# Spreading the first pair of dt and dx of run one by fp32 products on TensorE, and moving z, the next xi and the convolution behind the first scans

## The chip, the cores and the metric

The kernel runs on all 8 cores of one Trainium2 chip. Each core takes 4 of the 32 batch items, and no core talks to another. The metric is the device time of the slowest core in microseconds. Within a core, five engines work side by side, each through its own queue in order: TensorE (PE), VectorE (DVE), ScalarE (ACT), GpSimd (POOL), and SyncE (SP), whose queue issues every DMA. Semaphores tie them together.

## The reference, cut to what matters

The input of 32 images goes through an attention over 4 by 4 pixel blocks, a two-direction state-space layer, and a mixture of experts:

```
h = tok(x)                                   # attention
h = h + attn(layernorm(h))                   # forward scan, norm, flip, backward scan, convolution
h = h + ffn(layernorm(h))                    # 16 experts, the best 2
```

The change is within the state-space layer, whose core is

```
xi = silu(x @ win_x + b);  z = x @ win_z + b
proj = xi @ wx + b
dt = softplus(proj[:128] + dt_bias);  B, C = the rest of proj
h[p,n] = h[p,n] * exp(dt[p] * A[p,n]) + dt[p] * xi[p] * B[n]      # over time
y[p]   = sum_n h[p,n] * C[n] + D[p] * xi[p];   out = (y * silu(z)) @ wo
```

with 8 heads of 16 rows p each and 16 states n. Beside it a depthwise convolution of width 3 along time with gelu is added to the output.

## The kernel before, in words

**Tiling.** A core works in four runs of the state-space layer: forward on batch half 0, forward on half 1, backward on half 0, backward on half 1 (`RUNS`). In the code they are r = 0 to 3; "run one" of the title is r = 0. One run has 512 columns (two sequences of 256 steps). A tile of 128 partitions is 8 heads by 16 states, and k = 0 to 15 counts the 16 rows of a head. So a run has 16 scans of 128x512, done in 8 pairs.

**One pair.** For each pair DVE multiplies the spread dx by B (`inject`, L1258), and then scans (`scan`, L1266) with the decay factors. The scan's states go to POOL, which multiplies them by C (L1197), and PE sums them over n (`sum_states`, L852).

**Spreading.** dt and dx = dt * xi exist as tiles of 128 rows (p by head). Each scan needs one row per head repeated over 16 states. For dt, SP writes the tile to DRAM (`save_dt`, L1450) and reads it back pair by pair into one of four landing places, each 512 KB (`land_dt`, L1461). ACT then takes the exponential (`decay`, L1091). For dx, the tile is split into three bf16 parts, high, middle and low, by ACT and DVE or POOL in turns (`split`, L1074 and L1078, `part_rest` L999, `part_low` L1003). PE spreads them into four PSUM banks (`spread_dx`). The first two pairs take three bf16 products per k straight from the parts (L829). The other six take one product per k from `rows`, where the three parts have been stacked by three SBUF to SBUF DMAs (`stack_dx`, L1470).

**Order.** Each engine's queue is written out by hand. In run r, after pair k, the tables `PE_AT`, `ACT_AT`, `DVE_AT` and `POOL_AT` say which side work of the next run stands there. Ahead of run 0 stand these, engine by engine:

- PE: the dt product of xi (in `first`), then in `rest` centre(1), b, c, variance(1), z of run 0, xi and z of run 1 (the eight records at L806), then the twelve bf16 products of pairs 0 and 1.
- ACT: silu of xi, softplus, square(1), `split(0)` (b, high part, c, middle part), the inverse root of half 1, then the decays from pair 0 on.
- DVE: dt, dx, the rest, the low part, `scale(1)` (the normalised x of half 1, L1248), the three instructions of the convolution (L1279, L1282, L1285), then inject and scan of pair 0.
- SP: save dt, land pairs 0 and 1, stack dx, land pairs 2 to 7. Pair i of a run (n = 16r + 2i) is issued once the decay of scan n - 6 is done, when its landing place is free.

In run 0 ACT switches its table after the decays of pair 2, does silu of z and of the next xi, and switches back (L1151 to L1156). After pair 3 comes the softplus of run 1 (L1051 to L1059), and POOL then adds dt of run 1 (L988) for `save_dt(1)`.

Of the kernel before, what the change touches and what calls it, by code (L numbers as in the profile page):

```python
# [43 lines left out]
LANDINGS, DECAYS, STATES, HIDDENS, ACTS = 8, 8, 16, 4, 4  # L44
PAIRS = N // 2
PIECES = [(k, 2) for k in range(0, N - 2, 2)] + [(N - 2, 1), (N - 1, 1)]
PICKS = HALVES * T // 128


PE_AT = [  # L50
    {"skip": 0, "dtp": 1, "b": 2, "c": 2},
    {"skip": 1, "out": 0, "variance": 0, "xi": 1, "dtp": 2, "b": 3, "c": 3},
# [9 lines left out]
DVE_AT = [  # L62
    {},
    {"gated": 0, "scale": 1},
# [34 lines left out]
class Core:  # L99


    def __init__(self, nc):
        self.nc = nc
        self.sems = {}
        self.weights_in = nc.alloc_semaphore("weights_in")
        self.out_written = nc.alloc_semaphore("out_written")
        self.pack = nc.alloc_sbuf_tensor("pack", [128, PACKED], F32)
        self.bsel = nc.alloc_sbuf_tensor("bsel", [128, 4 * 128], F16)
        self.rsel = nc.alloc_sbuf_tensor("rsel", [96, 4 * 128], BF16)
        self.psel = nc.alloc_sbuf_tensor("psel", [128, 4 * 128], BF16)  # L110
        self.wq = nc.alloc_sbuf_tensor("wq_folded", [128, 128], F32)
        self.wk = nc.alloc_sbuf_tensor("wk_folded", [128, 128], F32)
        self.wv = nc.alloc_sbuf_tensor("wv_folded", [128, 128], F32)
        self.cols = nc.alloc_sbuf_tensor("cols", [128, 16], F32)
        self.neg_a = nc.alloc_sbuf_tensor("neg_a", [128, 2 * SP], F32)
        self.h = nc.alloc_sbuf_tensor("h", [128, COLS], F32)
        self.x = nc.alloc_sbuf_tensor("x_norm", [128, COLS], F32)
        self.wo_centred = nc.alloc_sbuf_tensor("wo_centred", [128, C], F32)
        self.w_raw = nc.alloc_sbuf_tensor("w_raw", [128, 2 * EXPERTS * HID], F32)
        self.ident = nc.alloc_sbuf_tensor("ident", [128, 128], F32)  # L120
        self.w3 = nc.alloc_sbuf_tensor("w3", [128, EXPERTS * C], F32)
        self.arena_words = 39200
        self.arena = nc.alloc_sbuf_tensor("arena", [128, self.arena_words], F32)
        self.psum = nc.alloc_psum_tensor("psum", [128, 8 * BANK], F32)
        self.used = 0
# [30 lines left out]

def attention_and_tower(core, xin, params, bsel, rsel, psel, weights, out):

# [49 lines left out]
    with nc.Block() as block:  # L208
        @block.sync
        def _(sp):  # L210
# [9 lines left out]
            sp.dma_start(core.rsel[:, :], rsel).then_inc(S("late_params_in"), 16)  # L220
            sp.dma_start(core.psel[:, :], psel).then_inc(S("late_params_in"), 16)
            for kept, source in zip((core.w_raw, core.ident, core.w3), weights):
                sp.dma_start(kept[:, :], source).then_inc(core.weights_in, 16)
# [41 lines left out]
        def _(act):  # L265
# [85 lines left out]
            base(0)  # L351
            act.wait_ge(S("late_params_in"), 64)
            act.activation(core.neg_a[:, 0:SP], p("f_alog"), ACT.Exp)
# [5 lines left out]
        def _(dve):  # L359
# [35 lines left out]
            def fold_late():  # L395

                dve.wait_ge(S("late_params_in"), 64)
                for i, d in enumerate("fb"):
# [142 lines left out]
        def _(pe):  # L541
# [23 lines left out]
            def fold_late():  # L565
                pe.wait_ge(S("late_params_in"), 64)
                pe.wait_ge(S("q_scaled"), STEPS)
# [211 lines left out]
def tower_tensor(pe, core, t, S):  # L779
# [36 lines left out]
    def spread_dx(r, i):  # L816

        for k in (2 * i, 2 * i + 1):
            n = SP * r + k
            j, m = divmod(k, 4)  # L820
            if k == 0:
                pe.wait_ge(S("dx_part"), 3 * (r + 1))
            if k == 4:
                pe.wait_ge(S("dx_rows"), 48 * (r + 1))
            if n >= 4:
                pe.wait_ge(S("scan"), n - 3)
            if k < 4:
                for part in range(3):
                    mm = pe.matmul(wide(t.dx_bank, n, 1), core.psel[:, 128 * k:128 * k + 128], t.parts[part],  # L829
                                   start=(part == 0), stop=(part == 2))  # L830
                mm.then_inc(S("dx_mm"), 1)
                continue
            pe.matmul(wide(t.dx_bank, n, 1), core.rsel[:, 128 * j:128 * j + 128],  # L833
                      t.rows[r % 2][0:96, m * WIDE:(m + 1) * WIDE], start=True, stop=True).then_inc(S("dx_mm"), 1)

    def skip(r):
# [80 lines left out]

    def rest():
        centre(1)
        project_xi(0, "b")  # L920
        project_xi(0, "c")
        variance(1)
        project_in(0, "z")
        project_in(1, "xi")
        project_in(1, "z")
        for r in range(4):
            at = PE_AT[r]
            if r == 0:
                spread_dx(0, 0)
                spread_dx(0, 1)  # L930
            if r > 0:
# [51 lines left out]
def tower_chain(engine, t, S):  # L983
# [6 lines left out]
    def times_xi(r):  # L990
        engine.wait_ge(S("dt"), r + 1)
        engine.wait_ge(S("xi"), r + 1)
        if r >= 1:
            engine.wait_ge(S("dx_part"), 3 * r)
        engine.tensor_tensor(t.dx, t.dt, t.xi[r % 2], ALU.mult).then_inc(S("dx"), 1)

# [11 lines left out]
def tower_scalar(act, core, t, S):  # L1008
# [36 lines left out]
    def softplus(r):  # L1045
# [23 lines left out]
    def part_high(r):  # L1069
        act.wait_ge(S("dx"), r + 1)  # L1070
        if r >= 1:
            act.wait_ge(S("dx_rows"), 48 * r)
            act.wait_ge(S("dx_mm"), SP * (r - 1) + 4)
        act.activation(t.parts[0], t.dx, ACT.Copy).then_inc(S("dx_part"), 1)  # L1074

    def part_middle(r):
        act.wait_ge(S("dx_rest"), r + 1)
        act.activation(t.parts[1], t.rest, ACT.Copy).then_inc(S("dx_part"), 1)  # L1078

    def decay(r, i):  # L1080

        for k in (2 * i, 2 * i + 1):
            n = SP * r + k
            if k % 2 == 0:
                act.wait_ge(S(f"dt_in{n % LANDINGS}"), 16 * (n // LANDINGS + 1))
            if n >= DECAYS:
                act.wait_ge(S("scan"), n - DECAYS + 1)
            if n == 0:
                act.wait_ge(S("starts"), 1)
            at = SP * (r // 2) + 4 * (k % 4) + k // 4  # L1090
# [46 lines left out]
    act.preload_act_table_set("natural_log_exp_and_others")  # L1137
    softplus(0)
    square(1)
    split(0)  # L1140
    inverse_root(1)
    for r in range(4):
        for k in range(PAIRS):
            decay(r, k)
            at = ACT_AT[r]
# [90 lines left out]
def tower_vector(dve, core, t, S):  # L1236
# [149 lines left out]
    def rest():  # L1386
# [3 lines left out]
        part_low(0)  # L1390
        scale(1)
        convolve()
        for r in range(4):
            at = DVE_AT[r]
            for k in range(PAIRS):
                inject(r, k)
                for piece, w in PIECES:
                    if piece // 2 == k:
                        scan(r, piece, w)
                if k == at.get("gated"):  # L1400
                    gated(r - 1)
# [43 lines left out]
def tower_sync(sp, core, t, S, out):  # L1445
# [6 lines left out]
    def land_dt(r, i):  # L1452

        n = SP * r + 2 * i
        j, m = divmod(2 * i, 4)
        if i == 0:
            sp.wait_ge(S("dt_saved"), 16 * (r + 1))
# [15 lines left out]
    for r in range(4):  # L1473
        save_dt(r)
        land_dt(r, 0)
        land_dt(r, 1)
        stack_dx(r)
        for i in range(2, PAIRS):
            land_dt(r, i)
# [28 lines left out]

def program(nc, xin, params, bsel, rsel, psel, ident, wmoe, w3, out):
    core = Core(nc)  # L1510
    with core.stage():
        attention_and_tower(core, xin, params, bsel, rsel, psel, (wmoe, ident, w3), out)

# [101 lines left out]
```

## Time and profile before

| what | value |
|---|---|
| time, median of 3 runs | 313.32 us (312.85 to 314.25) |
| the profiled execution's own time | 315.48 us |
| its span, first to last instruction, slowest core (core 7) | 313.4 us |
| spans of cores 0 to 7 | 309.8, 309.5, 301.6, 305.6, 303.6, 308.7, 309.4, 313.4 us |
| mean granted TensorE clock, cores 0 to 7 | 0.832, 0.832, 0.839, 0.852, 0.846, 0.838, 0.805, 0.818 |
| busy in the span: PE, DVE, ACT, POOL | 68%, 69%, 48%, 51% |

The span leaves out what lies before the first instruction and after the last, some 2 us. On core 7 the attention lasts until about 93 us, run 0 from there to about 134 us, run 1 to 166 us, run 2 to 200 us, run 3 to 241 us, and the experts to the end. A row gives the start of an instruction, its duration, engine and line, what it writes and reads, and in brackets how long its engine had sat idle before it and on whom it had waited.

### The profile page before, as it was taken

Reading aid. Unit: us, or ns where it says so; the run is one execution under the profiler, and the core shown is the slowest. Engines: PE = TensorE matmul, PEld = TensorE weight load, DVE = VectorE, ACT = ScalarE, POOL = GpSimd, SP = SyncE. Lnnn points to the kernel's source line nnn. Section 1 sums busy time; section 2 is a strip of 40 time slices with the busy share of each in tenths; the row PEclk is TensorE's granted clock in tenths of the full one; section 3 lists DMA queues with packets and bytes.
Section 4 is the critical chain, followed back from the end, with each engine's and each line's share of the span. In section 5 each row is a group of like instructions: output and inputs, shape, how many; then the busy total and the mean of one; then the engine's idle time right before and its main releaser. Section 6 shows DMA issues by size and latency. Waiting matters only on the chain.

```text
span 313.4 us, 2632 instructions; the slowest of 8 cores (301.6 to 313.4 us)
## 1 busy us (share of the span) xinstructions
PE 212.0 (68%) x804; PEld 74.2 (24%) x804; DVE 215.9 (69%) x233; ACT 149.1 (48%) x220; POOL 160.3 (51%) x100
## 2 busy tenths in 40 slices
PE   0098996963557467578748794749336697499993
PEld 0072342421225212115102330113001142133331
DVE  0646639789886779996997799876997237344442
ACT  1511593433375388845943677436302175233330
POOL 0027014005110266983599439989746335478882
PEclk9999999998599857695967687585555789599999
DMA  6999100000003995797069903994000653054510
GB/s 133 339 284 341 47 0 0 1 0 1 0 2 69 225 238 120 160 227 201 0 159 206 241 15 81 187 245 109 0 0 12 236 161 134 5 185 152 178 40 17
DMA packets 11857, 37.22 MB, mean 119 GB/s; under 512 B 1316, under 2 KB 3652, under 8 KB 11588
## 3 DMA queue, kind: packets, MB, share of 16 engines
q1 hardware_dynamic: 11844, 37.06, 45.5%
q8 instruction: 6, 0.10, 0.1%
q14 instruction: 7, 0.06, 0.1%
HBM read 34.11 MB, written 1.38 MB: 113 GB/s over the span
## 4 chain that ended last, share of the span: by engine, by line
PE 28%; DVE 27%; DMA 15%; issue 11%; ACT 10%; POOL 6%; SPq 1%; POOLq 0%; DVEq 0%; ACTq 0%
DMA arena<-dt_rows 11%; PE psum L599 5%; DVE arena L1266 5%; PE psum L903 5%; DVE psum L1258 4%; PE psum L894 4%; PE psum L895 3%; DMA arena<-in_xin 3%; POOL arena L1197 3%; DVE arena L458 3%; DVE arena L419 2%; PE psum L547 2%; ACT arena L1091 2%; PE psum L796 2%; DVE arena L450 2%
## 5 line engine op out<-in xcount | busy, mean ns | idle before, releaser
L1197 POOL TENSOR_TENSOR arena<-arena 128x1024 f32<-128x1024 f32 (+1 forms) x36 | 75.5, 2110 | 45.3 <-DVE arena L1266 43.9
L1266 DVE TENSOR_TENSOR_SCAN arena<-arena,psum 128x1024 f32<-128x1024 f32 (+1 forms) x36 | 73.3, 2047 | 7.7 <-ACT arena L1091 3.0
L1091 ACT ACTIVATE arena<-arena,neg_a 128x510 f32<-128x510 f32 x64 | 41.9, 709 | 31.9 <-DMA arena<-dt_rows 30.1
L1213 POOL TENSOR_TENSOR arena<-arena 128x512 f32<-128x512 f32 x32 | 40.3, 1266 | 24.9 <-ACT arena L1122 19.3
L1377 DVE TENSOR_TENSOR arena<-psum,arena 128x512 f32<-128x512 f32 x32 | 22.1, 691 | 34.6 <-POOL arena L1213 31.9
L1258 DVE TENSOR_TENSOR psum<-psum,arena 128x1024 f32<-128x1024 f32 x32 | 38.9, 1215 | 2.7 <-PE psum L829 2.6
L833 PE MATMUL psum<-arena,rsel 96*128 96x512 bf16 x48 | 20.0, 508 | 22.8 <-DVE arena L1266 18.6
L1122 ACT ACTIVATE arena<-psum 128x512 f32<-128x512 f32 x32 | 18.9, 596 | 30.2 <-PE psum L895 30.1
L852 PE MATMUL psum<-arena,pack 128*32 128x512 f32 x128 | 25.2, 871 | 11.8 <-POOL arena L1197 11.8
L894 PE MATMUL psum<-arena 128*128 128x512 f16 x64 | 26.7, 417 | 2.5 <-DVE arena L1266 2.5
L895 PE MATMUL psum<-arena 128*128 128x512 f16 x64 | 26.4, 412 | 0.0
L903 PE MATMUL psum<-arena,w 128*64 128x256 f32 x128 | 21.2, 414 | 0.9 <-DVE arena L1377 0.9
L829 PE MATMUL psum<-arena,psel 128*128 128x512 bf16 x48 | 15.4, 473 | 6.1 <-POOL arena L1003 3.3
L250 POOL TENSOR_TENSOR arena<-arena 128x1024 f32<-128x1024 f32 x2 | 4.7, 2355 | 27.4 <-ACT arena L328 27.4
L599 PE MATMUL psum<-arena,wk_folded 128*128 128x512 f32 x32 | 15.6, 626 | 3.3 <-DVE arena L433 3.3
L814 PE MATMUL psum<-arena,pack 128*128 128x512 f32 x24 | 14.0, 690 | 3.2 <-ACT arena L1034 3.1
L599 PE MATMUL psum<-arena,wv_folded 128*128 128x512 f32 x32 | 15.1, 605 | 1.2 <-ACT arena L307 0.7
L234 POOL TENSOR_TENSOR arena<-arena 128x2048 f32<-128x2048 f32 x1 | 4.5, 4516 | 21.0 <-DMA arena<-in_xin 21.0
L307 ACT ACTIVATE arena<-psum 128x1024 f32<-128x1024 f32 x8 | 8.2, 1022 | 13.9 <-PE psum L599 13.9
L833 PEld LDWEIGHTS psum<-arena,rsel 96*128 96x128 bf16 x48 | 3.7, 109 | 42.0 <-DVE arena L1266 28.3
L806 PE MATMUL psum<-x_norm,pack 128*128 128x256 f32 x32 | 10.3, 472 | 3.2 <-DVE x_norm L1248 3.2
L555 PE MATMUL psum<-arena,pack 128*128 128x128 f32 x6 | 1.6, 448 | 15.5 <-DVE arena L380 15.5
(171 smaller groups left out, 333.5 us busy)
## 6 DMA issues: line engine op xcount, KB each, us to landing
arena<-dt_rows SPq DMA_DIRECT2D x32, 512.0 KB, 8.5
arena<-d_rows SPq DMA_DIRECT2D x16, 512.0 KB, 3.8
arena<-in_xin SPq DMA_DIRECT2D x8, 512.0 KB, 11.1
w_raw<-in_wmoe SPq DMA_DIRECT2D x1, 2048.0 KB, 21.9
arena<-arena SPq DMA_DIRECT2D x12, 128.0 KB, 7.8
pack<-in_params SPq DMA_DIRECT2D x1, 1178.0 KB, 17.0
dt_rows<-arena SPq DMA_DIRECT2D x4, 256.0 KB, 2.0
w<-in_w SPq DMA_DIRECT2D x1, 512.0 KB, 21.5
```

The lines of the kernel that those rows point to most:

```text
L599: mm = pe.matmul(dst[:, b * BANK:(b + 1) * BANK], weights, source[:, b * BANK:(b + 1) * BANK], start=True, stop=True)
L833: pe.matmul(wide(t.dx_bank, n, 1), core.rsel[:, 128 * j:128 * j + 128], t.rows[r % 2][0:96, m * WIDE:(m + 1) * WIDE], start=True, stop=Tru ...
L852: mm = pe.matmul(t.y_bank[r % 2][32 * m:32 * m + 32, :], p("ysel", 32 * j, 32), wide(t.state, 4 * quad + m, 1), start=False, stop=(j == 3))
L894: pe.matmul(bank[n % len(bank)], t.w_high[:, at:at + HID], t.tokens[j], start=True, stop=False)
L895: pe.matmul(bank[n % len(bank)], t.w_low[:, at:at + HID], t.tokens[j], start=False, stop=True).then_inc(S(name), 1)
L903: mm = pe.matmul(t.y_bank[j][64 * q:64 * q + 64, 0:T], core.w3[:, 64 * e:64 * e + 64], t.hidden[n % HIDDENS][:, q * T:(q + 1) * T], start= ...
L1091: act.activation(by_seq(wide(t.decay, n, 1))[:, :, 1:T], by_seq(wide(t.landing, n, 1))[:, :, 1:T], ACT.Exp, scale=core.neg_a[:, at:at + 1] ...
L1197: pool.tensor_tensor(part, part, t.cm[r % 2].unsqueeze(1).to_broadcast([128, w, WIDE]), ALU.mult).then_inc(S("ch"), w)
L1213: pool.tensor_tensor(part, part, wide(t.landing, n, 1), ALU.mult).then_inc(S("act_d"), 1)
L1258: dve.tensor_tensor(pair, pair, t.bm[r % 2].unsqueeze(1).to_broadcast([128, 2, WIDE]), ALU.mult).then_inc(S("inject"), 2)
L1266: dve.tensor_tensor_scan(wide(t.state, n, w), wide(t.decay, n, w), wide(t.dx_bank, n, w), 0.0, ALU.mult, ALU.add)\
L1377: dve.tensor_tensor(t.hidden[n % HIDDENS], t.h2_bank[n % 4], t.act_h[n % ACTS], ALU.mult).then_inc(S("hidden"), 1)
```

## The change

Run 0's pair 0 no longer goes through DRAM or the bf16 parts. Two fp32 products with a selection matrix of 32 rows (`fsel`) spread rows of `dt` straight from its tile into PSUM banks 2 and 3, and ACT takes the exponential from there (`first_decay`). Two more fp32 products spread `dx` into banks 0 and 1. Pairs 1, 2 and 3 of run 0 are spread from the bf16 parts, three products of 32 rows per k, instead of pair 1 alone. The other runs keep two pairs from the parts, now also with 32 rows.

Moved: on PE, centre(1), c and variance(1) stand among the spreads, z of run 0 behind them, and xi and z of run 1 behind the spread of pair 2. On DVE, `scale(1)` stands behind the scan of pair 0 and the convolution behind the scan of pair 1. On ACT, b stands first, then high part, first decay, middle part, second decay, c, square(1), inverse root. SP lands pairs 1, 2 and 3 of run 0, then stacks dx, then lands pairs 4 to 7. One small DMA (`fsel`, 32 KB) is added early in the kernel.

```diff
+DIRECT = (8, 4, 4, 4)
 PE_AT = [
-    {"skip": 0, "dtp": 1, "b": 2, "c": 2},
+    {"skip": 0, "xi": 0, "dtp": 1, "b": 2, "c": 2},
 DVE_AT = [
-    {},
+    {"first_scale": 0, "conv": 1},
...
+            sp.dma_start(core.fsel[:, :], fsel).then_inc(S("late_params_in"), 16)
...
-            act.wait_ge(S("late_params_in"), 64)
+            act.wait_ge(S("late_params_in"), 80)
...
-            if k == 0:
+            if r == 0 and i == 0:
+                pe.wait_ge(S("dx"), 1)
+                pe.matmul(wide(t.dx_bank, k, 1), core.fsel[:, 128 * k:128 * k + 128], t.dx[0:32, :], start=True, stop=True)\
+                  .then_inc(S("dx_mm"), 1)
+                continue
+            if r == 0 and i == 1:
+                pe.wait_ge(S("decay"), 2)
+            if k == (2 if r == 0 else 0):
                 pe.wait_ge(S("dx_part"), 3 * (r + 1))
-            if k == 4:
+            if k == DIRECT[r]:
                 pe.wait_ge(S("dx_rows"), 48 * (r + 1))
             if n >= 4:
                 pe.wait_ge(S("scan"), n - 3)
-            if k < 4:
+            if k < DIRECT[r]:
+                group = slice(32 * j, 32 * j + 32)
                 for part in range(3):
-                    mm = pe.matmul(wide(t.dx_bank, n, 1), core.psel[:, 128 * k:128 * k + 128], t.parts[part],
+                    mm = pe.matmul(wide(t.dx_bank, n, 1), core.psel[group, 128 * m:128 * m + 128], t.parts[part][group, :],
                                    start=(part == 0), stop=(part == 2))
...
+    def spread_dt():
+        pe.wait_ge(S("dt"), 1)
+        for k in range(2):
+            pe.matmul(wide(t.dx_bank, 2 + k, 1), core.fsel[:, 128 * k:128 * k + 128], t.dt[0:32, :], start=True, stop=True)\
+              .then_inc(S("dt_mm"), 1)
...
     def rest():
+        project_xi(0, "b")
+        spread_dt()
+        spread_dx(0, 0)
+        project_xi(0, "c")
         centre(1)
-        project_xi(0, "b")
-        project_xi(0, "c")
+        spread_dx(0, 1)
         variance(1)
         project_in(0, "z")
-        project_in(1, "xi")
-        project_in(1, "z")
         for r in range(4):
             at = PE_AT[r]
-            if r == 0:
-                spread_dx(0, 0)
-                spread_dx(0, 1)
...
     def times_xi(r):
+        if r == 1:
+            engine.wait_ge(S("dx_mm"), 2)
...
+    def first_decay(k):
+        act.wait_ge(S("dt_mm"), k + 1)
+        if k == 0:
+            act.wait_ge(S("starts"), 1)
+        act.activation(by_seq(wide(t.decay, k, 1))[:, :, 1:T], by_seq(wide(t.dx_bank, 2 + k, 1))[:, :, 1:T], ACT.Exp,
+                       scale=core.neg_a[:, 4 * k:4 * k + 1]).then_inc(S("decay"), 1)
...
     softplus(0)
+    plain(0, "b", t.bm[0], t.b_bank[0])
+    part_high(0)
+    first_decay(0)
+    part_middle(0)
+    first_decay(1)
+    plain(0, "c", t.cm[0], t.low_bank)
     square(1)
-    split(0)
     inverse_root(1)
     for r in range(4):
         for k in range(PAIRS):
-            decay(r, k)
+            if r > 0 or k > 0:
+                decay(r, k)
...
         part_low(0)
-        scale(1)
-        convolve()
         for r in range(4):
...
+                if k == at.get("first_scale"):
+                    scale(1)
+                if k == at.get("conv"):
+                    convolve()
...
         save_dt(r)
-        land_dt(r, 0)
-        land_dt(r, 1)
+        ahead = (1, 2, 3) if r == 0 else (0, 1)
+        for i in ahead:
+            land_dt(r, i)
         stack_dx(r)
-        for i in range(2, PAIRS):
+        for i in range(ahead[-1] + 1, PAIRS):
             land_dt(r, i)
```

## Rows read from the trace of the kernel before

**Rows 1.** The page, the chain that ended last: shares of the span by line

```profile
DMA arena<-dt_rows 11%; PE psum L599 5%; DVE arena L1266 5%; PE psum L903 5%; DVE psum L1258 4%; PE psum L894 4%; PE psum L895 3%; DMA arena<-in_xin 3%; POOL arena L1197 3%; DVE arena L458 3%; DVE arena L419 2%; PE psum L547 2%; ACT arena L1091 2%; PE psum L796 2%; DVE arena L450 2%
```

**Rows 2.** Timeline of DVE, core 7, run 0's start: start, duration, instruction, idle before

```profile
94.97 0.69 DVE L988 TENSOR_TENSOR arena<-arena 128x512 f32<-128x512 f32 x1 [0.84 <-ACT arena L1059]
95.69 0.69 DVE L995 TENSOR_TENSOR arena<-arena 128x512 f32<-128x512 f32 x1
...
99.65 0.49 DVE L1279 TENSOR_SCALAR arena<-x_norm,pack 128x512 f32<-128x512 f32 x1
...
100.96 0.75 DVE L1285 SCALAR_TENSOR_TENSOR arena<-x_norm,pack,arena 128x510 f32<-128x510 f32 x1
103.09 1.23 DVE L1258 TENSOR_TENSOR psum<-psum,arena 128x1024 f32<-128x1024 f32 x1 [1.38 <-PE psum L829]
105.29 2.29 DVE L1266 TENSOR_TENSOR_SCAN arena<-arena,psum 128x1024 f32<-128x1024 f32 x1 [0.96 <-ACT arena L1091]
107.50 1.21 DVE L1258 TENSOR_TENSOR psum<-psum,arena 128x1024 f32<-128x1024 f32 x1
108.83 2.29 DVE L1266 TENSOR_TENSOR_SCAN arena<-arena,psum 128x1024 f32<-128x1024 f32 x1
...
117.83 2.29 DVE L1266 TENSOR_TENSOR_SCAN arena<-arena,psum 128x1024 f32<-128x1024 f32 x1 [2.05 <-ACT arena L1091]
```

**Rows 3.** Timeline of ACT, core 7, run 0

```profile
98.74 0.42 ACT L1026 ACTIVATE arena<-arena 128x256 f32<-128x256 f32 x1
...
103.87 1.33 ACT L1091 ACTIVATE arena<-arena,neg_a 128x510 f32<-128x510 f32 x2 [4.72 <-DMA arena<-dt_rows]
106.47 1.33 ACT L1091 ACTIVATE arena<-arena,neg_a 128x510 f32<-128x510 f32 x2 [1.27 <-DMA arena<-dt_rows]
110.62 1.33 ACT L1091 ACTIVATE arena<-arena,neg_a 128x510 f32<-128x510 f32 x2 [2.82 <-DMA arena<-dt_rows]
...
116.42 1.33 ACT L1091 ACTIVATE arena<-arena,neg_a 128x510 f32<-128x510 f32 x2
...
119.45 0.63 ACT L1059 ACTIVATE arena<-arena 128x512 f32<-128x512 f32 x1
```

**Rows 4.** Timeline of SP, core 7: the DMA issues

```profile
95.69 0.33 SPq L1450 DMA_DIRECT2D dt_rows<-arena  x1
97.73 1.27 SPq L1461 DMA_DIRECT2D arena<-dt_rows  x2
99.04 1.94 SPq L1470 DMA_DIRECT2D arena<-arena  x3
101.02 17.26 SPq L1461 DMA_DIRECT2D arena<-dt_rows  x6
121.45 0.34 SPq L1450 DMA_DIRECT2D dt_rows<-arena  x1
125.19 1.15 SPq L1461 DMA_DIRECT2D arena<-dt_rows  x2
```

**Rows 5.** Timeline of PE, core 7: fp32 products show as two records each

```profile
91.23 1.12 PE L814 MATMUL psum<-arena,pack 128*128 128x512 f32 x2 [0.78 <-ACT arena L1034]
...
94.72 1.88 PE L814 MATMUL psum<-arena,pack 128*128 128x512 f32 x4
...
101.50 2.75 PE L829 MATMUL psum<-arena,psel 128*128 128x512 bf16 x12
...
114.58 2.07 PE L814 MATMUL psum<-arena,pack 128*128 128x512 f32 x2 [2.37 <-ACT arena L1034]
```

**Rows 6.** Windows of core 7: busy by engine, granted clock, DMA share, GB/s

```profile
94.00:96.00 2.00, 1.82 (x5) 1.06 (x6) 1.12 (x3) 1.49 (x4) 0.00 (x0) 1.00 0.00 0
...
118.00:120.00 2.00, 2.00 (x9) 0.50 (x2) 2.00 (x1) 1.97 (x5) 0.00 (x0) 0.50 0.28 41
```

**Rows 7.** Timeline of run 1 on core 7, ACT's decays, then DVE's x_norm

```profile
140.74 1.33 ACT L1091 ACTIVATE arena<-arena,neg_a 128x510 f32<-128x510 f32 x2 [0.71 <-DMA arena<-dt_rows]
...
144.60 0.48 DVE L1248 SCALAR_TENSOR_TENSOR x_norm<-psum,cols,arena 128x256 f32<-128x256 f32 x1 [2.46 <-ACT arena L1026]
```

**Rows 8.** Window of core 6: the same columns as rows 6

```profile
100.00:102.00 2.00, 2.00 (x6) 1.62 (x5) 1.44 (x2) 0.00 (x0) 0.00 (x0) 0.50 0.83 158
```

More of the change, by code:

```diff
@@ L110, in __init__ @@
         self.psel = nc.alloc_sbuf_tensor("psel", [128, 4 * 128], BF16)
+        self.fsel = nc.alloc_sbuf_tensor("fsel", [32, 2 * 128], F32)
         self.wq = nc.alloc_sbuf_tensor("wq_folded", [128, 128], F32)
@@ L154, in bank, with attention_and_tower @@
         return self.psum[:, b * BANK:(b + n) * BANK]
-def attention_and_tower(core, xin, params, bsel, rsel, psel, weights, out):
+def attention_and_tower(core, xin, params, bsel, rsel, psel, fsel, weights, out):
     nc, p, S = core.nc, core.p, core.sem
@@ L395, in fold_late @@
             def fold_late():
-                dve.wait_ge(S("late_params_in"), 64)
+                dve.wait_ge(S("late_params_in"), 80)
                 for i, d in enumerate("fb"):
@@ L565, in fold_late @@
             def fold_late():
-                pe.wait_ge(S("late_params_in"), 64)
+                pe.wait_ge(S("late_params_in"), 80)
                 pe.wait_ge(S("q_scaled"), STEPS)
@@ L1053, in softplus @@
             act.wait_ge(S("dt_saved"), 16 * r)
+            act.wait_ge(S("dt_mm"), 2)
             act.wait_ge(S("dx"), r)
@@ L1072, in part_high @@
             act.wait_ge(S("dx_rows"), 48 * r)
-            act.wait_ge(S("dx_mm"), SP * (r - 1) + 4)
+            act.wait_ge(S("dx_mm"), SP * (r - 1) + DIRECT[r - 1])
         act.activation(t.parts[0], t.dx, ACT.Copy).then_inc(S("dx_part"), 1)
@@ L1084, in decay @@
             if k % 2 == 0:
-                act.wait_ge(S(f"dt_in{n % LANDINGS}"), 16 * (n // LANDINGS + 1))
+                act.wait_ge(S(f"dt_in{n % LANDINGS}"), 16 * (n // LANDINGS + (n % LANDINGS > 0)))
             if n >= DECAYS:
                 act.wait_ge(S("scan"), n - DECAYS + 1)
-            if n == 0:
-                act.wait_ge(S("starts"), 1)
             at = SP * (r // 2) + 4 * (k % 4) + k // 4
@@ L1455, in land_dt @@
         j, m = divmod(2 * i, 4)
-        if i == 0:
+        if i == (1 if r == 0 else 0):
             sp.wait_ge(S("dt_saved"), 16 * (r + 1))
@@ L1506, in tower_sync, with program @@
     sp.wait_ge(core.out_written, 32)
-def program(nc, xin, params, bsel, rsel, psel, ident, wmoe, w3, out):
+def program(nc, xin, params, bsel, rsel, psel, fsel, ident, wmoe, w3, out):
     core = Core(nc)
     with core.stage():
-        attention_and_tower(core, xin, params, bsel, rsel, psel, (wmoe, ident, w3), out)
+        attention_and_tower(core, xin, params, bsel, rsel, psel, fsel, (wmoe, ident, w3), out)
 def kernel(**inputs):
@@ L1550 @@
     r128 = np.arange(128)
-    psel = np.concatenate([r128[:, None] == 4 * (i[None] % 8) + m for m in range(4)], 1)
+    psel = np.concatenate([r128[:, None] % 32 == 4 * (i[None] % 8) + m for m in range(4)], 1)
     def ph(w):
@@ L1601 @@
               "bsel": bsel.astype(np.float16), "rsel": rsel.astype(mybir.dt.np(BF16)), "psel": psel.astype(mybir.dt.np(BF16)),
+              "fsel": psel[0:32, 0:256].astype(f32),
               "ident": np.eye(128).astype(f32),
```

## The prediction, made before the change was run

> **What bounds the kernel now.** I read the chain that ended last first. Its largest single line is the landing of spread dt rows, 11% of the span [rows 1]. So dt's way through DRAM sets the end in places, and the question is whether run 0 is one of them. The timeline of DVE answers. The dx tile is done at 95.69 + 0.69 = 96.38, yet the first scan starts only at 105.29 [rows 2]. Two things hold it. Inject 0 waits for PE until 103.09, since PE does z of run 0 and xi and z of run 1 before the spreads. Then the scan waits for its decays, which ACT could not take before 103.87, when the first landing was in [rows 3]. That landing was issued at 97.73, after the 2.04 us of the save [rows 4], and took 6.1 us.
>
> From then on scans follow each other every 3.54 us (105.29 to 108.83), one inject and one scan of DVE, with one more stall: the scan of pair 3 starts at 117.83 after 2.05 us of waiting for ACT [rows 2]. ACT had begun pair 2's decays at 110.62, late by its landing, and pair 3's could only start 5.80 us after that, behind two table loads and three silus [rows 3]. Without this wait pair 3 would scan at 115.8. After it, DVE is back to back to the end of run 0.
>
> In run 1 the next stall is the wait for x_norm at 144.60, 2.46 us, behind ACT's decays of pair 3, which waited for their landing until 140.74 [rows 7]. That landing comes from the stream that starts when dt of run 1 is saved, 121.45 to 125.19 [rows 4]. Dt of run 1 itself needs the softplus of run 1, done at 119.45 + 0.63 = 120.08 on ACT [rows 3]. So two leads matter: DVE's at the scan of pair 3, and that of ACT's chain.
>
> **Pair 0 by fp32 products.** The price per product is there. A product of 512 fp32 columns that starts with PE waiting runs 1.12 us from 91.23, and I take 1.25 us until another engine sees it. Two in a row take 1.88 us, so each further one costs about 0.9 [rows 5]. These are 128-row products. The new ones have 32 rows and the same 512 columns. A product with fewer rows could cost less, and 0 is not possible, since the bf16 product of 512 columns costs 2.75 / 12 = 0.23. I take 0.9, the nearest row, and keep 0.23 and the slow 2.07 [rows 5] as the ends. The clock is 1.00 (2.4 GHz) at 94 to 96 [rows 6]. b now stands right behind the attention's last product, so PE is free when dt is done at 95.66 [rows 2]: products of dt at 96.9 and 97.8, of dx at 98.7 and 99.6. ACT's two new exponentials (0.67 each, as in the row of two decays in 1.33) fit beside the parts and are done near 99.2. Inject 0 can start at 99.6 instead of 103.09, and scan 0 at 100.9 instead of 105.29: 4.3 us earlier.
>
> **The way to scan 1.** Behind the dx products PE has c (0.9, to 100.5), centre(1) (half the columns, to 101.0), six bf16 products for pair 1 (1.38, to 102.4) and variance(1) (to 103.0). Two ACT steps of 0.42 [rows 3] give 103.85, x_norm 104.3, inject 1 105.5. The decays of pair 1 are the other input. That pair is now the first landing, so it comes at 103.83 as pair 0's did, and ACT is done at 105.2 [rows 3]. Scan 1 starts near 105.6 instead of 108.83: 3.2 us earlier. The two inputs are nearly level, so a faster product would give at most 0.3.
>
> **The convolution.** It ran from 99.65 to 101.71 under the wait for PE, so it was free [rows 2]. Now its 2.06 us are on DVE's path between scans 1 and 2: scan 2 near 111.2, scan 3 near 114.8. It is paid for twice over. Pair 2's landing no longer stands behind the stacking of dx, so ACT can start its decays at 106.47 (the second landing) and not at 110.62, and its pair 3 decays are done at 106.47 + 5.80 + 1.33 = 113.6 [rows 3]. The old wait at scan 3 is gone, covered by the convolution. Scan 3: 114.8 instead of 117.83, **DVE's lead 3.0 us**. Without that new cover (were pair 3's decays as late as before) the lead would be 0.
>
> **ACT's chain.** It is ahead by 110.62 - 106.47 = 4.15 us from pair 2 on, so the softplus of run 1 ends near 115.9. POOL has by then done its product for pair 2, or nearly, so dt of run 1 can be saved about 4.1 us earlier, near 117.4.
>
> **The landings.** Run 0 now lands seven pairs, not eight. Before, pair 1 came 2.6 us after pair 0, and pair 2 4.15 us later with the stacking in between [rows 3]; so a pair costs some 2.2 and the stacking 2.0. The new stream: 103.8, 106.4, pair 3 at 108.6, stacking 110.6, pairs 4 to 7 at 112.8, 115.0, 117.2 and 119.4. Pair 4 is wanted by ACT at 116, and the stacked rows at 113. Before, the stream had a gap at 118 to 120 (share 0.28, [rows 6]), as pair 7 had to wait for its landing place. Now it has none, and the save of run 1 lines up behind pair 7 and is done near 121.3, against 125.19. Run 1's landings and its wait at 144.60 move forward by 3.9.
>
> **Small edits at nothing.** PE's four extra bf16 products for pairs 2 and 3, and run 1's xi and z, fall in times when PE waits for scans; xi of run 1 is ready near 106.5 at full clock and near 108 at half, ACT asks for it at 109. If that cover fails, pair 3's decays slip by the same amount, of which 1.2 us are free (113.6 against 114.8). The `fsel` load is 32 KB, a sixteenth of one landing, and is issued in the first microseconds for a use at 95. Queued behind the waits added on PE are c, centre and z; they are counted above.
>
> **The sum.** Between DVE's 3.0 and ACT's 4.1 I take 3.6, since core 7 has 2.46 us of slack on DVE at 144.60 and so goes with ACT's lead, while a core without that slack goes with DVE's. Own time of the profiled execution: 315.5 - 3.6 = 311.9, its span 313.4 to 309.8. The median stood 2.2 below that execution, so the median becomes 313.3 - 3.6 = **309.7 us**.
>
> **Rivals.**
> A, the forecast: lead 3.0 to 4.1 kept to the end, 309.2 to 310.3, and 308.6 to 311.3 with the other cores' scatter. Chance 0.60.
>
> B, more: PE now has the spreads of pairs 2 and 3 and run 1's xi and z to do between 103 and 109, and may so have the upper clock for run 1's dt product, which took 2.07 at the lower one [rows 5]. About 1 us more on ACT's chain and in later runs: 307.3 to 308.6. Chance 0.11.
>
> C, the lead is given back at the landings. The save behind landings took 3.74 us (121.45 to 125.19) against 2.04 on an empty queue [rows 4]. The stream without a gap could put two landings, 4.4 us, before the save, and a landing may cost 2.6 and not 2.2: four of them after the stacking then end at 121 and the save at 123 to 125. The lead at 144.60 becomes 0 to 2 us: 311.3 to 313.3. For it speaks that two landings of one size stood 2.6 apart where I work out 2.2 for the others [rows 3]. Against it, the total traffic is 512 KB less. The Trainium skill has this queueing as a rule (DMA: Bandwidth & Descriptors, Queues, rings and completion order): each DMA engine takes descriptors in ring order, and a completion count lands only after that engine's earlier writes. By that rule the save can't overtake; the trace's 3.74 against 2.04 agrees. Chance 0.19.
>
> D, slower: the fp32 chain meets the lower clock. Core 6 has 0.50 (1.2 GHz) at 100 to 102 [rows 8], and a product at that clock took 2.07 instead of 1.12 [rows 5]. With 1.8 per product from 95.7 on: dx products 103.1, c 104.9, centre 105.8, pair 1's products 108.5, variance 109.5, x_norm 110.7, scan 1 112.0, then convolution, scan 3 at 121.1 against 117.83: 3.3 us later, 316.6. It decides from where x_norm comes after 107.3, 3.0 later than worked out. Against it: core 7 has 1.00 at 94 to 96 [rows 6], and after the change PE waits only once between there and 103, about 1 us before dt. The Trainium skill speaks for it (TensorE: Matmul & The Clock Gate, HAM oscillation): bursts of products parted by waits can fall back to the low clock again and again. By that rule the drop could come on any core; on core 7 the trace shows 1.00 here, so it does not agree yet. Chance 0.10.
>
> **Numbers.** 0.5% is 1.6 us, about what a measurement of this kernel can tell from no change. Faster by more than that: A, B and a little of C, 0.74. Within: most of C and a little of D, 0.17. Slower: D, 0.09. The range goes from B's lower end to C's upper end, 307.3 to 313.2, and leaves out D and slivers of B and C.
>
> **What would show it.** In the profile after, on core 7: first inject near 99.6 and scan near 101; the products of `fsel` at 0.9 each; x_norm near 104; scan 1 near 105.6; convolution between scans 1 and 2; scan 3 near 114.8 with no wait for ACT; pair 2's decays near 106.5; run 1's save issued near 117.4 and done near 121.3; x_norm of run 1 near 140.7. I am wrong if the clock column shows 0.5 at 96 to 103, if the first landing comes later than 104, or if the save of run 1 takes over 5 us.

## The result: slower by 2.9%

| | median | runs |
|---|---|---|
| before | 313.09 us | 4 (312.69 to 314.25) |
| changed | 322.02 us | 4 (321.11 to 322.86) |
| ratio | 1.0287 | 95% interval 1.0246 to 1.0329 |

The forecast was 309.7 us (307.3 to 313.2), and the time moved the other way. Its rival D, the lower clock of TensorE on the fp32 chain at 316.6 us, had been given 0.10. The lower clock is what came: on all eight cores the two fp32 products of dx take 3.5 to 3.6 us instead of 1.88, and the loss goes further than run 0. The experiments below ask whether it came for D's reason, the waits.

In some executions of any of these kernels the cores of one die show a lower clock and take longer, so below a median is over all runs of a kernel, while a ratio and its interval leave those executions out and need not be the quotient of the two medians.

The list of cores of the changed kernel (span, mean granted clock of TensorE, 1.00 being 2.4 GHz and 0.50 being 1.2 GHz) shows it at a glance. Its eight cores stand at 0.776 to 0.806. Before, they stood at 0.805 to 0.852:

```profile
core 0: 318.7 us, clock 0.795
...
core 2: 315.6 us, clock 0.776
core 3: 319.1 us, clock 0.779
...
core 7: 312.1 us, clock 0.806
```

The timeline of the slowest core of the changed kernel, core 3, PE alone, shows the start of run 0. It answers to [rows 5]:

```profile
95.04 2.73 PE L851 MATMUL psum<-arena,fsel 32*128 32x512 f32 x4 [1.43 <-DVE arena L1004]
...
97.57 3.62 PE L826 MATMUL psum<-arena,fsel 32*128 32x512 f32 x4
...
101.12 2.08 PE L817 MATMUL psum<-arena,pack 128*128 128x512 f32 x2
...
103.98 2.74 PE L840 MATMUL psum<-arena,psel 32*128 32x512 bf16 x6
```

A product of fp32 shows as two records, so x4 is two products. On this core the products of dt begin at the upper clock and end at the lower; on four others they stay at the upper one and take 1.98 to 2.01 us. The two of dx take 3.62 us, against 1.88 for two products of this length before [rows 5]. c takes 2.08, and the six bf16 products 2.74 where half of the twelve before is 1.38. DVE of the same core (answers to [rows 2]), with GpSimd's row at the convolution:

```profile
94.30 0.69 DVE L1004 TENSOR_TENSOR arena<-arena 128x512 f32<-128x512 f32 x1 [1.18 <-ACT arena L1078]
...
101.33 1.23 DVE L1289 TENSOR_TENSOR psum<-psum,arena 128x1024 f32<-128x1024 f32 x1 [2.83 <-PE psum L826]
102.69 2.29 DVE L1297 TENSOR_TENSOR_SCAN arena<-arena,psum 128x1024 f32<-128x1024 f32 x1
...
108.77 0.42 DVE L1279 SCALAR_TENSOR_TENSOR x_norm<-psum,arena 128x256 f32<-128x256 f32 x1 [3.80 <-ACT arena L1044]
...
110.47 2.29 DVE L1297 TENSOR_TENSOR_SCAN arena<-arena,psum 128x1024 f32<-128x1024 f32 x1
...
112.90 2.44 POOL L1228 TENSOR_TENSOR arena<-arena 128x1024 f32<-128x1024 f32 x1 [5.45 <-DVE arena L1297]
...
113.17 2.72 DVE L1313 SCALAR_TENSOR_TENSOR arena<-x_norm,pack,arena 128x510 f32<-128x510 f32 x1
...
117.95 2.29 DVE L1297 TENSOR_TENSOR_SCAN arena<-arena,psum 128x1024 f32<-128x1024 f32 x1
```

Dt is done at 94.99. The first scan starts 7.7 us later, not 5.2 as worked out; the wait for x_norm is 3.80 us, and the second scan starts 15.5 us after dt, not 9.9. The convolution's second instruction takes 2.72 us, where its third instruction took 0.75 before [rows 2], and the two are of one size.

To compare kernels whose attention ends at other times, I take stretches between scans in the timelines of DVE, one profiled execution for each kernel, and of each stretch the median over the eight cores. Scans are numbered by pair, 0 to 7 in run 0, 8 on in run 1, 16 in run 2, 24 in run 3 (the halves of a run's last pair are shown as one); us:

| kernel (time) | dt to scan 0 | to scan 1 | to scan 3 | 3 to 8 | 8 to 10 | 10 to 16 | 16 to 18 | 18 to 24 | 24 to 31 | dt to 31 |
|---|---|---|---|---|---|---|---|---|---|---|
| before (313.1) | 10.1 | 13.6 | 22.1 | 17.8 | 9.2 | 22.3 | 9.9 | 21.5 | 35.7 | 139.0 |
| changed (322.0) | 7.1 | 13.2 | 24.2 | 18.0 | 10.9 | 23.4 | 11.4 | 23.1 | 36.3 | 147.2 |

The scans come 8.2 us later at the end, which is the 8.9 us of the result but for 0.7. Some 2.1 of them arise before scan 3 of run 0. Nearly all of the other 6 arise in runs 1 to 3, in which the order of work is as before. The one thing that differs there is that the products from the parts read 32 rows instead of 128.

### The profile page after: what moved, and what is told of

The parts are those of the page before. It is cut to its first block, busy times and chain, and to the rows that moved or that the text cites. A ratio compares the mean times of both kernels' runs of the same rounds, so it can differ in the third digit from the quotient of the medians.

```text
span 319.1 us, 2654 instructions; the slowest of 8 cores (312.1 to 319.1 us)
## 1 busy us (share of the span) xinstructions
PE 231.0 (72%) x814; PEld 78.8 (25%) x814; DVE 217.2 (68%) x233; ACT 149.6 (47%) x220; POOL 160.5 (50%) x100
## 3 DMA queue, kind: packets, MB, share of 16 engines
HBM read 33.62 MB, written 1.38 MB: 110 GB/s over the span
## 4 chain that ended last, share of the span: by engine, by line
PE 40%; DVE 29%; issue 12%; ACT 8%; DMA 5%; POOL 3%; SPq 1%; POOLq 0%; DVEq 0%; ACTq 0%
DVE arena L1297 8%; PE psum L602 6%; DVE psum L1289 6%; PE psum L840 4%; PE psum L921 4%; PE psum L912 4%; PE psum L913 3%; PE psum L870 3%; DMA arena<-dt_rows 3%; DMA arena<-in_xin 3%; PE psum L817 2%; PE psum L550 2%; DVE arena L461 2%; DVE arena L453 1%; POOL arena L1228 1%
## 5 line engine op out<-in xcount | busy, mean ns | idle before, releaser
L1116 ACT ACTIVATE arena<-arena,neg_a 128x510 f32<-128x510 f32 x62 | 40.5, 711 | 19.9 <-DMA arena<-dt_rows 18.2
L1408 DVE TENSOR_TENSOR arena<-psum,arena 128x512 f32<-128x512 f32 x32 | 22.1, 691 | 33.6 <-POOL arena L1244 30.9
L870 PE MATMUL psum<-arena,pack 128*32 128x512 f32 x128 | 27.5, 946 | 10.4 <-POOL arena L1228 10.4
L844 PE MATMUL psum<-arena,rsel 96*128 96x512 bf16 x44 | 18.0, 502 | 21.7 <-DVE arena L1297 21.6
L840 PE MATMUL psum<-arena,psel 32*128 32x512 bf16 x54 | 22.2, 571 | 6.3 <-POOL arena L1021 3.3
L817 PE MATMUL psum<-arena,pack 128*128 128x512 f32 x24 | 16.8, 796 | 2.3 <-ACT arena L1074 1.6
L602 PE MATMUL psum<-arena,wv_folded 128*128 128x512 f32 x32 | 16.8, 663 | 1.2 <-ACT arena L310 0.7
L237 POOL TENSOR_TENSOR arena<-arena 128x2048 f32<-128x2048 f32 x1 | 4.5, 4509 | 19.1 <-DMA arena<-in_xin 19.1
L809 PE MATMUL psum<-x_norm,pack 128*128 128x256 f32 x32 | 11.6, 520 | 1.4 <-DVE x_norm L1279 1.4
L453 DVE TENSOR_TENSOR arena<-psum,arena 128x1024 f32<-128x1024 f32 x8 | 9.6, 1214 | 4.0 <-PE psum L602 4.0
```

Source lines behind the costliest of these rows:

```text
L602: mm = pe.matmul(dst[:, b * BANK:(b + 1) * BANK], weights, source[:, b * BANK:(b + 1) * BANK], start=True, stop=True)
L817: pe.matmul(bank, p(d + "_wx", 128 * i, 128), t.xi[r % 2], start=True, stop=True).then_inc(S(f"{name}_mm"), 1)
L840: mm = pe.matmul(wide(t.dx_bank, n, 1), core.psel[group, 128 * m:128 * m + 128], t.parts[part][group, :], start=(part == 0), stop=(part == 2))
L870: mm = pe.matmul(t.y_bank[r % 2][32 * m:32 * m + 32, :], p("ysel", 32 * j, 32), wide(t.state, 4 * quad + m, 1), start=False, stop=(j == 3))
L1116: act.activation(by_seq(wide(t.decay, n, 1))[:, :, 1:T], by_seq(wide(t.landing, n, 1))[:, :, 1:T], ACT.Exp, scale=core.neg_a[:, at:at + 1] ...
```

## The experiments

**Theory R**: products of 32 rows let TensorE's clock fall where products of 128 rows hold it, although they take the same time. **Theory P**: the clock falls by where TensorE waits, in the new order; rows don't matter. The first four experiments take each kind of product, and both, back to 128 rows, and give the kernel before the narrow rows alone.

**e1: bf16 products at 128 rows.** The rows that carry no weight are zeros in the selection matrix; the data read with them are not zeros.

```diff
-                    mm = pe.matmul(wide(t.dx_bank, n, 1), core.psel[group, 128 * m:128 * m + 128], t.parts[part][group, :],
+                    mm = pe.matmul(wide(t.dx_bank, n, 1), core.psel[:, 128 * k:128 * k + 128], t.parts[part],
```

> The changed kernel, but the bf16 products of the parts take all 128 rows again (selection matrices with zeros in the unused rows) in all four runs; the fp32 products keep 32 rows. Theory R (products of 32 rows let TensorE's clock fall, those of 128 rows hold it): runs 1 to 3 get back the upper clock at their first pairs, where the changed kernel shows 0.50 for some 16 us at 136 to 152 and again at 168 to 188, while run 0 still shows 0.50 behind the fp32 products. Time 315 to 318 us against 322 of the changed kernel. Theory P (the position of the waits on TensorE sets the clock, rows don't matter): clock and time as in the changed kernel, 321 to 323 us.

**e4: fp32 products at 128 rows.**

```diff
-                pe.matmul(wide(t.dx_bank, k, 1), core.fsel[:, 128 * k:128 * k + 128], t.dx[0:32, :], start=True, stop=True)\
+                pe.matmul(wide(t.dx_bank, k, 1), core.fsel[:, 128 * k:128 * k + 128], t.dx, start=True, stop=True)\
...
-            pe.matmul(wide(t.dx_bank, 2 + k, 1), core.fsel[:, 128 * k:128 * k + 128], t.dt[0:32, :], start=True, stop=True)\
+            pe.matmul(wide(t.dx_bank, 2 + k, 1), core.fsel[:, 128 * k:128 * k + 128], t.dt, start=True, stop=True)\
```

> The changed kernel, but only the four fp32 products of dt and dx take 128 rows; the bf16 products of the parts keep 32. Theory R: run 0's start gets the upper clock (scan 1 near 106 on most cores), runs 1 to 3 stay at 0.50 at their first pairs; 316 to 320 us. Theory P: as the changed kernel, 321 to 323 us.

**e2: both edits.**

> The changed kernel, but all of its spreading products take 128 rows: the bf16 ones of the parts and the fp32 ones of dt and dx. Theory R: the clock stays at 1.00 from 92 to 104 and at the starts of runs 1 to 3; x_norm comes near 104, scan 1 near 105.6, and the time is what was predicted less the longer convolution, 309 to 312 us. Theory P: 0.50 from about 96 on as in the changed kernel, 321 to 323 us.

**e3: the kernel before, with 32 rows.**

```diff
-                    mm = pe.matmul(wide(t.dx_bank, n, 1), core.psel[:, 128 * k:128 * k + 128], t.parts[part],
+                    mm = pe.matmul(wide(t.dx_bank, n, 1), core.psel[0:32, 128 * k:128 * k + 128], t.parts[part][0:32, :],
```

> The kernel before, with one edit: the bf16 products from the parts read 32 rows instead of 128. Order and all else as before. Theory R: the starts of runs 1 to 3 and the twelve products at 101 lose the upper clock, 316 to 320 us. Theory P: no change, 312 to 314 us.

Measured, beside the kernel before at 313.5 us on the same chip (the changed kernel, top left, had been measured earlier beside 313.1):

| fp32 \ bf16 products | 32 rows | 128 rows |
|---|---|---|
| 32 rows | 322.0 (ratio 1.029) | e1: 318.7, 1.018 (1.011 to 1.024) |
| 128 rows | e4: 316.2, 1.012 (1.006 to 1.018) | e2: 312.2, 0.995 (0.991 to 0.999) |

and e3 316.9 us, ratio 1.014 (1.008 to 1.020). Theory P fails in all four. R's ranges hold e3 and e4; e1 (315 to 318 expected) and e2 (309 to 312) are just above them. The rows of the fp32 products are worth about 6 us (5.8 and 6.5), those of the bf16 products about 4 (3.4 and 4.0), and the two nearly add up. The stretches say where:

| kernel | dt to scan 0 | to scan 1 | to scan 3 | 3 to 8 | 8 to 10 | 10 to 16 | 16 to 18 | 18 to 24 | 24 to 31 | dt to 31 |
|---|---|---|---|---|---|---|---|---|---|---|
| e1 | 7.6 | 14.6 | 25.6 | 17.8 | 8.1 | 23.9 | 9.9 | 23.7 | 36.0 | 144.0 |
| e4 | 5.3 | 10.1 | 21.1 | 17.8 | 10.7 | 23.0 | 11.1 | 22.9 | 36.4 | 143.3 |
| e2 | 5.3 | 10.1 | 21.1 | 17.8 | 8.4 | 22.8 | 9.9 | 21.5 | 35.4 | 137.0 |
| e3 | 9.6 | 13.2 | 22.2 | 17.8 | 10.4 | 22.8 | 10.9 | 22.8 | 36.6 | 143.5 |

Rows of the fp32 products set run 0 (7.6 or 5.3 to scan 0), and rows of the bf16 products set 8 to 10 and 16 to 18, in the new order and in the old. That scan 3 comes at 25.6 in e1 and at 24.2 in the changed kernel is no loss by the rows: the cores of both fall into two groups (scan 1 at 13.2 or 15.2 to 15.5 in the changed kernel, at 12.9 or 14.6 in e1), and the larger group is the early one in the changed kernel and the late one in e1.

The fp32 products with the clock held, core 6 of e2, beside the 3.62 us above:

```profile
97.49 1.98 PE L851 MATMUL psum<-arena,fsel 128*128 128x512 f32 x4 [1.19 <-DVE arena L1004]
...
99.31 1.88 PE L826 MATMUL psum<-arena,fsel 128*128 128x512 f32 x4
```

TensorE waits 1.19 us ahead of them there, as on most cores of the changed kernel. Rows alone differ, and on all eight cores of e2 the clock stays at 1.00 from 94 to 112. Windows of core 0 at the start of run 1, first e3, then e2 (columns: length, busy PE, PEld, DVE, ACT, POOL; then granted clock, DMA share, GB/s):

```profile
128.00:152.00 24.00, 19.63 (x61) 6.03 (x61) 20.55 (x16) 15.78 (x23) 17.65 (x10) 0.57 0.80 182
```

```profile
128.00:152.00 24.00, 18.00 (x65) 6.46 (x66) 22.63 (x17) 16.19 (x23) 16.88 (x10) 0.79 0.71 159
```

What happens there is best read in two timelines of PE, core 0. In the kernel before:

```profile
132.78 1.76 PE L852 MATMUL psum<-arena,pack 128*32 128x512 f32 x8
134.47 1.47 PE L829 MATMUL psum<-arena,psel 128*128 128x512 bf16 x6
135.99 1.06 PE L852 MATMUL psum<-arena,pack 128*32 128x512 f32 x8
137.30 0.59 PE L833 MATMUL psum<-arena,rsel 96*128 96x512 bf16 x2 [0.25 <-DVE arena L1266]
```

and in e3, where only the rows were changed:

```profile
132.27 2.71 PE L829 MATMUL psum<-arena,psel 32*128 32x512 bf16 x6 [2.60 <-DVE arena L1266]
134.91 1.94 PE L852 MATMUL psum<-arena,pack 128*32 128x512 f32 x8
136.78 2.74 PE L829 MATMUL psum<-arena,psel 32*128 32x512 bf16 x6
139.44 1.94 PE L852 MATMUL psum<-arena,pack 128*32 128x512 f32 x8
141.31 1.03 PE L833 MATMUL psum<-arena,rsel 96*128 96x512 bf16 x2
142.27 1.12 PE L863 MATMUL psum<-arena,wo_centred 128*64 128x256 f32 x4
```

Both start after a wait of 2.60 us. TensorE works without a break from 132.3 in e3 and yet stays at the lower clock (0.50) to its end at 143.4. The kernel before rises to the upper clock within its own stretch of this work: L852 takes 1.76, then 1.06. The other cores agree: the second six bf16 products of run 1 take 2.73 or 2.74 us on all eight cores of e3, and 1.47 on seven of the kernel before (1.77 on the eighth). The six 32-row products are not slower in themselves: at the upper clock they take 1.46 us (core 3 of the changed kernel at 113.81), as the 128-row ones do.

One part of what was expected of e3 did not come: its twelve 32-row products in run 0 were to lose the upper clock. On seven of eight cores they take 2.76 us, like the 2.75 before [rows 5], behind products of 128 rows at the upper clock, and scan 3 comes at 22.2 us (22.1 before). The clock came back among 32-row products, too: the changed kernel's cores all have it again by 112. So 32 rows do not forbid the upper clock. They let it go, or keep it from rising, in places where 128 rows do not.

**e5: 64 rows for all the products of the change.** As e2, with `[0:64]` in place of the full tiles.

> The changed kernel with all its spreading products (bf16 and fp32) at 64 rows, twice the rows that carry weights. If the fall of the clock follows the rows, the time lies between that of 32 rows (322.0 us) and that of 128 rows (312.2 us): 314 to 319 us, with part of the stretches at the starts of runs 1 to 3 back at 1.00. If it is something of the 32-row form itself, 64 rows behave as 128: 311 to 314 us.

Measured: 320.7 us (four runs, 317.6 to 321.5) beside 314.6 of the kernel before; there is no interval. The median is close to that of 32 rows and above both expected ranges, though one of the four runs lies in the upper one. The stretches at the runs' starts are those of 32 rows on the median core (8 to 10: 10.9, 16 to 18: 11.4). In run 0 the cores part: six start scan 0 at 5.3 us after dt, as with 128 rows, and two at 7.3 and 7.7, as with 32. The slowest core sets the time, and one of the two, core 3, has a span of 318.9. At the start of run 1 six 64-row products take 2.74 us at the lower clock (core 0), as the 32-row ones do in e3.

**e6: the kernel before, with the stacked products at 128 rows instead of 96.** GpSimd sets the 32 extra rows to zero once.

```diff
-                      t.rows[r % 2][0:96, m * WIDE:(m + 1) * WIDE], start=True, stop=True).then_inc(S("dx_mm"), 1)
+                      t.rows[r % 2][0:128, m * WIDE:(m + 1) * WIDE], start=True, stop=True).then_inc(S("dx_mm"), 1)
```

> The kernel before, with the products from the stacked rows at 128 rows instead of 96 (the last 32 rows are zeros, set once). If rows decide the clock, the stretches between the starts of the runs, where these products stand and the clock is now 0.50, rise, and the kernel before gets faster by 1 to 4 us: 309 to 312 us. If 96 rows are already as good as 128, or if TensorE is bound there by nothing, no change: 312.5 to 314.5 us.

Measured: 312.7 us beside 314.6, ratio 1.000 (0.995 to 1.005). No gain in time can be claimed. The clock did move: over the runs that the ratio compares, the mean granted clock of all cores is 0.855, against 0.840 of the kernel before. The stretch from scan 10 to 16, where these products stand, is 21.5 us on the median core (22.3 before), and scan 31 comes 137.1 us after dt, 1.9 less than before. The slowest core's time shows none of it.

**The rest of the forecast.** With all products at 128 rows, e2 is at 312.2 and not at 309.7. Its timeline on core 6 shows what is left:

```profile
107.66 2.29 DVE L1297 TENSOR_TENSOR_SCAN arena<-arena,psum 128x1024 f32<-128x1024 f32 x1 [0.99 <-ACT arena L1116]
...
109.86 0.46 DVE L1310 TENSOR_SCALAR arena<-x_norm,pack 128x512 f32<-128x512 f32 x1
...
110.09 2.43 POOL L1228 TENSOR_TENSOR arena<-arena 128x1024 f32<-128x1024 f32 x1 [2.62 <-DVE arena L1297]
110.36 2.71 DVE L1313 SCALAR_TENSOR_TENSOR arena<-x_norm,pack,arena 128x510 f32<-128x510 f32 x1
...
113.11 0.75 DVE L1316 SCALAR_TENSOR_TENSOR arena<-x_norm,pack,arena 128x510 f32<-128x510 f32 x1
```

The convolution takes 4.00 us from 109.86 to 113.86 and not 2.06. Its second instruction starts 0.27 us after GpSimd's product and ends 0.55 us after it. e7 and e9 ask whether this is a collision.

**e9: e2, with GpSimd's product of pair 1 held until the convolution is done.**

```diff
+        if n == 2:
+            pool.wait_ge(S("conv"), 3)
```

> The changed kernel with all products at 128 rows, and one added wait: GpSimd starts its product of pair 1 only when the convolution is done. If the 2.7 us of the convolution's second instruction are a collision with that product, it now takes 0.75 us, as it did in the kernel before, scan 2 comes 5.6 us after scan 1 instead of 7.5, and the time falls by up to 2 us to 310 to 312 us (GpSimd starts its product of pair 1 about where it ended up anyway). If it is slow by itself in this place, it stays at 2.7 us and the time at 312 to 314 us.

Measured: 310.4 us beside 313.9, ratio 0.989 (0.986 to 0.992). On core 6:

```profile
105.63 0.46 DVE L1312 TENSOR_SCALAR arena<-x_norm,pack 128x512 f32<-128x512 f32 x1
106.12 0.75 DVE L1315 SCALAR_TENSOR_TENSOR arena<-x_norm,pack,arena 128x510 f32<-128x510 f32 x1
106.91 0.75 DVE L1318 SCALAR_TENSOR_TENSOR arena<-x_norm,pack,arena 128x510 f32<-128x510 f32 x1
107.58 1.23 DVE L1291 TENSOR_TENSOR psum<-psum,arena 128x1024 f32<-128x1024 f32 x1
107.83 2.35 POOL L1230 TENSOR_TENSOR arena<-arena 128x1024 f32<-128x1024 f32 x1 [3.73 <-DVE arena L1318]
```

The instruction takes 0.75 us again, and scan 2 comes 5.5 us after scan 1 instead of 7.5. It is a collision with GpSimd. The Trainium skill has the rule (SBUF — State Buffer, SBUF: two separate sides): VectorE and GpSimd share a pair of ports, and of a VectorE instruction with two inputs in SBUF and a GpSimd one that reads SBUF, the one that starts first holds the pair for its whole length while the other is blocked. By that rule the instruction of e2 waits for GpSimd's end at 112.52 and then takes its 0.75, to 113.27; the row has its end at 113.07, so the trace agrees to 0.2 us.

**e7: e2, with the convolution by batch half.** Half 0 stands in VectorE's waits before the first inject, half 1 before the scan of pair 1.

```diff
         times_xi(0)
+        convolve(0, (0,))
         part_rest(0)
+        convolve(0, (1,))
         part_low(0)
+        convolve(0, (2,))
...
                 inject(r, k)
+                if k == at.get("conv"):
+                    convolve(1, (0, 1, 2))
```

> The changed kernel with all products at 128 rows, and the convolution cut by batch half: half 0 in the three waits of VectorE between dx and the first inject, half 1 between the inject and the scan of pair 1, where VectorE waits 1 us for the decays. Theory K (the convolution of 4.0 us, 2.0 of it a collision of its second instruction with GpSimd's product, is what keeps the 128-row version from its forecast): scan 2 comes 4.4 to 5 us after scan 1 instead of 7.5, the time falls by 2 to 3 us to 309 to 310.5 us. Rival (the lead in run 0 is given back in run 1 at the wait for landings): 311.5 to 313 us.

Measured: 310.1 us beside 314.6, ratio 0.986 (0.980 to 0.992). Scan 2 comes 3.5 us after scan 1, and scan 1 comes 5.9 after scan 0, so the two together are 9.4 instead of 12.3, and scan 3 comes 18.2 us after dt: 2.9 less than e2, 3.9 less than before. Theory K holds for run 0, and scan 2 comes even sooner than expected (4.4 to 5 us after scan 1), since half 1 is done ahead of scan 1. The lead of 3.9 us at scan 3 is kept: scan 31 comes 134.8 us after dt, 4.2 less than before. In the time about 2 of the 2.9 us gained on e2 arrive. The two were measured on different chips, and over the runs that the ratio compares the medians are 309.9 against 313.2 of the kernel before, 1.1% apart, so the gain is no closer known than its interval.

**e8: e7 and e6 together.**

> As the run before, and the products from the stacked rows at 128 rows as well. If rows decide the clock also there: 306 to 309 us. If 96 rows are as good as 128: as the run before, within 1 us.

Measured: 308.3 us beside 314.6, ratio 0.982 (0.976 to 0.989). That is the fastest kernel of the study, better than the one before and the changed one. Whether it beats e7 is open, as their intervals overlap. As in e6 the mean clock rises (0.869 against 0.852 in e7) and scans 10 to 16 take 21.5 us (22.7 in e7). Against that, its first scan comes 6.0 us after dt and not 5.3. GpSimd's zeroing of the extra rows runs until after dt (95.24 to 98.89 on core 0), and beside it the first instruction of the convolution takes 1.69 us instead of 0.35, on all eight cores. That this delays the scan is read from the rows; no run moved the zeroing away.

## Why the prediction was wrong

**Step by step.**

- *The products cost 0.9 each, "the nearest row", a row of 128-row products.* This is the step that failed. The duration at a given clock was right: two 32-row products of dt take 1.98 us where the clock is 1.00. What failed is the assumption under it, that the clock of the row holds for products of 32 rows. It fell, and the two of dx measured 1.8 us each. The clock is 0.50 at 100 to 102 on all eight cores, which was the first of the prediction's own signs of being wrong. With 128 rows (e2, e4) the first scan starts 5.3 us after dt on every core, and 5.2 had been worked out. With 32 rows it is 6.9 to 7.7.
- *A term left out.* Runs 1 to 3 read 32 rows now, too. The small edits at nothing name the extra bf16 products of run 0 and don't price this one, which changes no duration. It cost 3.4 us by e1 against the changed kernel and 3.4 us by e3 against the kernel before (4.0 by e2 against e4).
- *Rival D.* It had the right place, and its sum for run 0 (scan 1 at 16.3 us after dt) was near the 15.2 to 15.5 of the three cores on which it came last, though the median core has 13.2. I gave it 0.10 since the order of work leaves TensorE only one wait. The Trainium skill's rule (TensorE: Matmul & The Clock Gate, HAM oscillation) says that waits between bursts bring the clock down. Waits alone don't tell these kernels apart: e2 has the changed kernel's order and its wait of 1.19 us and holds the clock, and e3 has the order of the kernel before and loses it. D was right about the place and not about the reason. D had no term for runs 1 to 3, and so ended at 316.6, not 322.
- *Scan 1.* With the clock held it came 10.1 us after dt (9.4 to 11.0 over the cores of e2), against 9.9: right.
- *The convolution at 2.06 us.* It was read where GpSimd stood still. Moved behind a scan it collides with the product that this scan releases, and takes 4.00. This step missed by 1.9 us, by itself enough to bring the forecast of scan 3 from 19.1 to 21.1 us after dt, which is e2's number. DVE's lead at scan 3 is so 1.0 us in e2, where 3.0 had been worked out.
- *ACT's chain, 4.1 us ahead.* With the clock held (e2), run 1's save is issued 22.9 to 24.5 us after dt, 2.2 earlier than before on the median core; 21.7 had been forecast. The prediction let GpSimd be done with its product for pair 2 "or nearly". That product waits for scan 2, which the convolution delays, and adding dt waits for the product. On core 6 of e2 the softplus of run 1 is done at 117.95, and GpSimd is busy from 117.56 to 119.93. In e7, without the delay, the median save is issued 21.8 us after dt.
- *The landings (rival C).* They gave nothing back at e2's save: core 6 issues it 23.7 us after dt and has it done 2.1 us later, much as run 0 did on an empty queue. For run 1 of the kernel before it was 3.7 on core 7 [rows 4]. But e2's save comes 2 us later than forecast. In e7, where it comes on time, it takes 2.1 to 4.1 us over the cores, so C's queueing is there. The prediction had counted 3.9 us for it.

The timelines of ACT, GpSimd and SP on core 6 of e2 (SP answers to [rows 4]):

```profile
117.32 0.63 ACT L1078 ACTIVATE arena<-arena 128x512 f32<-128x512 f32 x1
117.56 2.37 POOL L1228 TENSOR_TENSOR arena<-arena 128x1024 f32<-128x1024 f32 x1 [5.04 <-DVE arena L1297]
```

```profile
99.76 3.55 SPq L1494 DMA_DIRECT2D arena<-dt_rows  x3
103.35 1.99 SPq L1503 DMA_DIRECT2D arena<-arena  x3
...
121.18 0.32 SPq L1483 DMA_DIRECT2D dt_rows<-arena  x1
123.25 1.16 SPq L1494 DMA_DIRECT2D arena<-dt_rows  x2
```

- *The idea of the change.* It is sound: with the clock held and the collision avoided it gives 1.1% (e9, interval 0.8 to 1.4) or 1.4% (e7, interval 0.8 to 2.0). e8 has one more edit, the stacked rows.

**What stays open.** Whether the number of rows decides, or the form that a product of 32 or 64 rows takes on TensorE, was not separated: 64 rows behave as 32 do, and 96 are nearly as good as 128, so it is not in proportion to the rows. Why the stretch from scan 10 to 16 is 22.8 in e2 and 22.3 before was not followed up. Nor was it tried whether zeros in the data of the unused rows would hold the clock as zeros in the selection matrix do.

## What to carry to other kernels

Cutting a product to the rows that carry weights saved no time on TensorE here, and it cost 3% (322.0 against 312.2 us): the clock fell and slowed all the products around it. Where the rows are there anyway, read all 128 and set the weights of the unused ones to zero, and check an edit that "changes no duration" against the granted clock of the stretches around it. A piece of VectorE work read as free in one place has another price behind an instruction that releases GpSimd; read beside it who starts at the same time.

## What the runs showed of the hardware

- TensorE's granted clock depended on the rows of the products and not only on its waits. Busy without a break from 132.3 to 143.4 in e3, with 32-row bf16 products between 128-row ones, it stayed at 1.2 GHz; with 128 rows in the same place the kernel before went to 2.4 GHz. Rows with zero weights held the clock (e1, e2).
- Products of 32 rows behind 128-row ones at 2.4 GHz kept it (twelve in 2.76 us in run 0 of e3).
- 64 rows were no better than 32 at the runs' starts, and split the cores (six to two) in run 0. 128 rows instead of 96 in the stacked products raised the mean granted clock from 0.840 to 0.855 (e6) and from 0.852 to 0.869 (e8 against e7), with no difference in time that could be told.
- A VectorE instruction of 0.75 us with both inputs in SBUF took 2.7 us beside a GpSimd product of 2.4 us, and 0.75 us again once GpSimd waited. One of 0.35 us with one tile as input took 1.69 us beside a GpSimd memset of 3.65 us (e8).
